# S4 mode tables made in the 16 slots of the token field, a sixteenth in each, with time on partitions

### What does this kernel compute?

```python
# token stage
h = gelu(conv1d(onehot, w1, b1, 3)); h = gelu(conv1d(h, w2, b2, 2))
ctx = sigmoid(conv1d(h, w3, b3, 1))[:, 0, :]
amps = emb[byte_sequence] * ctx[:, :, None]
for s in range(4):
    z = xd / (abs_w * multiscale_widths[s] + 1e-05)[..., None]
    basis = exp(-0.5 * z * z) * cos(phase[..., None] + 2 * pi * z)
    basis_total += basis * (amp_scale[..., None] * scale_weights[s] ** 2)
h = einsum('bsp,bsd->bpd', basis_total, amps)
# ... attention, FFN ...
# each of 4 S4 layers (64 channels h, 64 modes n)
dtA = (-exp(Alog) + 1j * Aim) * exp(log_dt)[:, None]
Cd = C * (exp(dtA) - 1.0) / A
vand = exp(dtA[:, :, None] * arange(L))
K = 2.0 * real(einsum('hn,hnl->hl', Cd, vand))      # y = causal convolution of u and K
# ... FFN
```

### Which lines change?

Mode tables are made in 16 units of 16 channels, one inside each field slot. Time now stands on partitions: rates and turns are written to DRAM once and broadcast to all partitions by DMA, unit by unit; the decay is one exponential of ScalarE whose scale is the partition's time, the turns one multiply-add of VectorE; so GpSimd does nothing here. A unit's table is stored as it is, transposed by 16 TensorE transposes between the slot's matmuls, evicted half by VectorE and half by ScalarE, stored, and used for its taps one slot later. The convolutions of all four batches run first, double-buffered, and the context row is turned to columns by TensorE instead of through DRAM. The ring of exponentials has 6 buffers instead of 4, the sine table is made slot by slot instead of batch by batch, and some input loads are issued from ScalarE's queue.

```diff
-RING = 4
+RING = 6
+XRING = 12
+TRING = 3
+UH = 16
+UNITS = NL * D // UH
# SyncE
+            def rates(u):
+                load(rb, dram(r_dram, u * UH * N, [[0, P], [1, UH * N]]), s["rb_in"])
+            def turns(u):
+                load(tb, dram(r_dram, NL * D * N + u * UH * N, [[0, P], [1, UH * N]]), s["tb_in"])
...
+            for n in range(SLOTS):
+                store_modes(n)
+                if n + 1 < UNITS:
+                    rates(n + 1)
+                if n + 2 < UNITS:
+                    sp.wait_ge(s["tm_done"], n + 2)
+                    turns(n + 2)
+                if n >= 1:
+                    store_turned(n - 1)
+                if n >= 2:
+                    store_taps(n - 2)
# GpSimd
-            def exponents(l, c):
...
-            def turned(l, c):
...
# ScalarE
+            def decays(u):
+                act.wait_ge(s["rb_in"], 16 * u + 16)
+                A(rb, rb, ACT.Exp, scale=cst[:, C_TC:C_TC + 1]).then_inc(s["ue_done"], 1)
+            def waves(u):
+                act.wait_ge(s["ph_ready"], u + 1)
+                A(vb[u % 2], vb[u % 2], ACT.Sin, scale=TWO_PI, bias=n3pi).then_inc(s["us_done"], 1)
...
             for n in range(SLOTS):
...
-                    A(ering[:, i % RING], xsq[b % 2][:, st], ACT.Exp,
+                    A(ering[:, i % RING], xsq[(NT * b + st) % XRING], ACT.Exp,
                       scale=tok[:, NT * b + st, 2 + sc:3 + sc]).then_inc(s["e_done"], 1)
-                    if sc == 1 and st == 1 and b:
+                    if st == 1 and n:
+                        turned_out(n - 1, 1)
+                    if st == 3 and sc == 1 and b:
                         field_out(b - 1)
-                if sc == 3 and b + 1 < B:
-                    tables(b + 1)
+                    if st == 4 and n:
+                        turned_out(n - 1, 3)
+                if n + 1 < UNITS:
+                    decays(n + 1)
+                    waves(n + 1)
+                act.wait_ge(s["tang_ready"], n + 1)
+                A(tab[n % TRING], tab[n % TRING], ACT.Sin, scale=TWO_PI, bias=n3pi).then_inc(s["t_done"], 1)
# TensorE
+            def mode_turn(u, g):
+                bank = 5 + g % 2
+                if g == 0:
+                    pe.wait_ge(s["v_ready"], u + 1)
...
+                if g == 3:
+                    pe.wait_ge(s["p_out_a"], 2 * u + 1)
+                for q in range(4):
+                    ins = pe.transpose(ps[:, bank, P * q:P * q + P],
+                                       vb[u % 2][:, 4 * g + q].rearrange("p k n -> p (k n)"), ident)
+                ins.then_inc(s["tr_ps"], 1)
...
             for n in range(SLOTS):
...
                 for st in range(NT):
...
+                    if st in (0, 1, 3, 4):
+                        mode_turn(n, (0, 1, 1, 2, 3)[st])
+                    if st == 2 and n + 1 < SLOTS:
...
+                        turns(n + 1, 0, 7)
+                    if st == 5:
+                        if n:
+                            embedded(n - 1)
+                        if n + 1 < SLOTS:
...
+                            turns(n + 1, 1, 7)
...
+                    if st == 6:
+                        if n:
+                            taps(n - 1)
# VectorE
+            def turned(u):
...
+                for k in range(2):
+                    ins = TS(vb_i[u % 2][:, :, k], tb, cst[:, C_TM:C_TM + 1], (0.75 - 0.25 * k) * 2.0 ** MANT,
+                             ALU.mult, ALU.add)
...
+                TS(vb_i[u % 2], vb_i[u % 2], (1 << MANT) - 1, ONE_BITS, ALU.bitwise_and, ALU.bitwise_or)\
+                    .then_inc(s["ph_ready"], 1)
+            def modes(u):
+                v.wait_ge(s["ue_done"], u + 1)
+                v.wait_ge(s["us_done"], u + 1)
+                TT(vb[u % 2], vb[u % 2], rb.rearrange("p h (a n) -> p h a n", a=1).broadcast_to([P, UH, 2, N]), ALU.mult)\
+                    .then_inc(s["v_ready"], 1)
...
             for n in range(SLOTS):
+                modes(n)
+                if n + 1 < UNITS:
+                    turned(n + 1)
...
+                turned_out(n, 0)
                 if n:
                     summed(n - 1)
...
+                turned_out(n, 2)
+                if n + 1 < SLOTS:
+                    weights(n + 1)
...
+                if n:
+                    taps_out(n - 1)
+                if b + 1 < B and sc == 2:
+                    digits(b + 1)
```

More of the change, by code:

```diff
@@ new lines, in tower_kernel @@
+        tab = [cut(TAB + L * j, L) for j in range(TRING)]
+        tab_i = [cut(TAB + L * j, L, dt=I32) for j in range(TRING)]
+        ering = cut(ER, RING, L)
+        hb = cut(HB, 2, L)
+        wts = [cut(WT + L * j, NT, 2, 64) for j in range(2)]
+        oneh = cut(ONEH, B * NT, 64)
+        vb = [cut(VB + 2048 * j, UH, 2, N) for j in range(2)]
+        vb_i = [cut(VB + 2048 * j, UH, 2, N, dt=I32) for j in range(2)]
+        flat4 = lambda t: t[:, :, :, :].rearrange("p a b c -> p (a b c)")
@@ new lines, in tower_kernel @@
+        pb = [flat4(xd)[:, 2048 * j:2048 * j + 2048].rearrange("p (h t) -> p h t", t=P) for j in range(2)]
+        xqf = flat4(xq)
+        rb = xqf[:, 0:1024].rearrange("p (h n) -> p h n", n=N)
+        tb = xqf[:, 1024:2048].rearrange("p (h n) -> p h n", n=N)
+        kst = xqf[:, 2048:3072].rearrange("p (k g t) -> p k g t", k=2, t=P)
+        coef = xqf[:, 3072:3072 + NL * D + 32]
+        skip = xqf[:, 3360:3424].rearrange("p (l g) -> p l g", l=NL)
+        zk = xqf[0:64, 3424:3552]
+        oh = [cut(ER + 1032 * j, 1032) for j in range(2)]
@@ L122, in tower_kernel @@
[L122 to L134, removed]
@@ L137, in tower_kernel @@
[L137 to L144, removed]
+        w3t = xqf[0:64, 3552:3555]
+        b1c, b2c, b3c = (xqf[:, 3556 + j:3557 + j] for j in range(3))
@@ L147, in tower_kernel @@
+        ldt, dtc = xqf[:, 3560:3562], xqf[:, 3562:3564]
+        assert o <= HB, o
+        xbs = flat4(xd)[:, 0:2064].bitcast(I32).rearrange("p (k c) -> p k c", k=2)
+        xb = [xbs[:, j] for j in range(2)]
+        w1r = flat4(xd)[:, 2064:2512]
+        w2r = flat4(xd)[0:64, 2512:3152]
+        row = cut(8192, 26, 2, N)
+        tin = cut(HB, 7, 2, 2, N)
         ampf = amp[:, :, :].rearrange("p t c -> p (t c)")
@@ L398, in _ @@
+            rates(0)
+            turns(0)
+            for i in range(2, B):
+                sp.wait_ge(s["oh_ready"], i - 1)
+                load_bytes(i)
+            sp.wait_ge(s["zk_ready"], 1)
             for l in range(NL):
                 load(k_dram[l][:, 0:P], zk, s["zk_stored"])
[L401 to L431, removed]
@@ L432, in _, with store_modes, store_turned @@
-            context(B - 1)
+            sp.wait_ge(s["tm_done"], 1)
+            turns(1)
+            def store_modes(u):
+                sp.wait_ge(s["v_ready"], u + 1)
+                load(v_dram[u // 4][:, (u % 4) * UH * P:(u % 4 + 1) * UH * P], vb[u % 2].rearrange("p h k n -> p (h k n)"),
+                     par["v_stored"][u % 2])
+            def store_turned(u):
+                sp.wait_ge(s["p_out_d"], 2 * u + 2)
+                sp.wait_ge(s["p_out_a"], 2 * u + 2)
+                load(p_dram[u // 4][:, (u % 4) * UH * P:(u % 4 + 1) * UH * P], pb[u % 2].rearrange("p h t -> p (h t)"),
+                     par["p_stored"][u % 2])
@@ L650, in _, with third_out @@
-            step(1)
-            with act.Fori(2, NL - 1) as i:
-                step(i)
-            step(NL - 1, True)
-            context_out(NL)
+            def third_out(i):
+                act.wait_ge(s["c3_ps"], i + 1)
+                for j in range(2):
+                    A(crow[i][64 * j:64 * j + 1, :], ps[64 * j:64 * j + 1, 6, :], ACT.Copy).then_inc(s["ctx_row"], 1)
+            first_out(0)
+            first_out(1)
+            second_out(0)
+            first_out(2)
+            third_out(0)
@@ L656, in _ @@
+            second_out(1)
+            first_out(3)
+            third_out(1)
+            second_out(2)
+            act.wait_ge(s["small_in"], 1)
+            A(ang, ang, ACT.Sin, scale=TWO_PI).then_inc(s["val_sin"], 1)
+            waves(0)
+            third_out(2)
+            second_out(3)
+            third_out(3)
             act.wait_ge(s["id_ready"], 1)
             A(idsig, elk[:, 66:67], ACT.Sigmoid).then_inc(s["small_out"], 1)
-            act.wait_ge(s["ctx_in"], 16 * B)
-            A(ctxp[:, :], ctxp[:, :], ACT.Sigmoid, bias=b3c).then_inc(s["small_out"], 1)
@@ new lines, in gathered, with second_conv @@
+            def gathered(i):
+                if i:
+                    pe.wait_ge(s["amp_out"], i)
+                else:
+                    pe.wait_ge(s["id_ready"], 1)
+                    pe.wait_ge(s["xt_out"], 1)
+                for t in range(NT):
+                    ins = mm(ps[:, 7, TOK * t:TOK * t + TOK], oh[i % 2][0:64, 3 + P * t:3 + P * t + P], gtab[0:64])
+                ins.then_inc(s["gat_ps"], 1)
+            def second_conv(i):
+                pe.wait_ge(s["h1_ready"], 2 * i + 2)
+                if i == 1:
```

(244 more changed lines are left out.)

580 lines of the change are left out of this document (188 added, 392 removed).

### Where does the old version spend its time?

One profiled execution on the slowest core, in us unless ns is written; L12 is line 12 of the kernel. 1 busy time (PEld: TensorE's weight loads), 2 busy tenths in 40 slices (PEclk: granted clock), 3 DMA queues, 4 the chain that ended last, 5 costly groups with the idle time before them and its releaser, 6 DMA issues. The chain is left out here.

```text
span 1381.1 us, 11876 instructions
## 1 busy us (share of the span) xinstructions
PE 902.0 (65%) x4560; PEld 424.7 (31%) x4560; DVE 775.0 (56%) x1092; ACT 464.4 (34%) x508; POOL 177.6 (13%) x69
## 2 busy tenths in 40 slices
PE   1004655658369898989589579444444446589998
PEld 1002333334023343434253233333324242222222
DVE  0887876764574545430554554776777774631232
ACT  0005345352245556566340213122222222312232
POOL 0615472720000000000000000102020200000000
PEclk9999876759679999999878779776767776665688
DMA  2203333334000000000200200845464600000000
GB/s 39 71 0 124 136 138 123 137 160 198 8 0 0 0 0 0 0 0 0 36 10 0 91 31 16 247 191 157 168 198 162 202 0 16 1 0 0 8 9 15
DMA packets 71154, 93.13 MB, mean 67 GB/s; under 512 B 30560, under 2 KB 65152, under 8 KB 65864
## 3 DMA queue, kind: packets, MB, share of 16 engines
q1 hardware_dynamic: 71112, 92.59, 20.0%
HBM read 57.70 MB, written 34.88 MB: 67 GB/s over the span
## 5 line engine op out<-in xcount | busy, mean ns | idle before, releaser
L844 PE MATMUL ps<-big 128*32 128x128 f32 (+8 forms) x1904 | 401.5, 507 | 71.4 <-POOL big L547 58.5
L844 PEld LDWEIGHTS ps<-big 128*32 128x32 f32 (+6 forms) x1904 | 151.9, 172 | 301.7 <-issue 254.7
L682 ACT ACTIVATE big<-big,amp 128x1024 f32<-128x1024 f32 x128 | 145.8, 1147 | 104.8 <-PE ps L844 104.6
L844 PE MATMUL ps<-big,xd 128*128 128x512 f32 x256 | 119.6, 621 | 24.6 <-DVE xd L1588 19.7
L844 PE MATMUL ps<-big,xq 128*128 128x512 f32 x256 | 118.5, 618 | 9.8 <-ACT big L682 9.8
L894 PE MATMUL ps<-cst,big 128*128 128x128 f32 x256 | 50.3, 358 | 103.2 <-DVE big L1491 54.9
L547 POOL TENSOR_TENSOR big<-xq,big 128x512 f32<-128x512 f32 x16 | 24.8, 1557 | 611.9 <-DVE xq L1845 611.9
L2005 DVE TENSOR_TENSOR big<-big,ps 128x512 f32<-128x512 f32 x64 | 43.6, 687 | 97.9 <-ACT big L817 97.4
L519 POOL TENSOR_TENSOR big<-big,cst 128x2048 f32<-128x2048 f32 x16 | 75.6, 4738 | 112.2 <-DVE big L1491 67.6
L817 ACT ACTIVATE big<-ps,big 128x512 f32<-128x512 f32 x64 | 43.8, 687 | 121.7 <-PE ps L844 121.6
L844 PEld LDWEIGHTS ps<-big,xd 128*128 128x128 f32 x256 | 49.0, 197 | 94.6 <-issue 71.7
(11 more groups left out here) (347 smaller groups left out, 1226.5 us busy)
## 6 DMA issues: line engine op xcount, KB each, us to landing
mode_tables<-big SPq DMA_DIRECT2D x16, 1024.0 KB, 4.1
big<-mode_tables_t SPq DMA_DIRECT2D x4, 4096.0 KB, 13.5
big<-mode_tables SPq DMA_DIRECT2D x4, 4096.0 KB, 12.4
big<-taps SPq DMA_DIRECT2D x4, 4096.0 KB, 26.4
mode_tables_t<-xd SPq DMA_DIRECT2D x8, 1024.0 KB, 4.4
mode_tables_t<-xq SPq DMA_DIRECT2D x8, 1024.0 KB, 4.2
pos<-_BS_continuous_positions SPq DMA_DIRECT2D x1, 2048.0 KB
big<-in_x SPq DMA_DIRECT2D x8, 256.0 KB, 6.0
```

The costliest lines, as they stand in the source:

```text
L682: A(ering[:, i % RING], xsq[b % 2][:, st], ACT.Exp, scale=tok[:, NT * b + st, 2 + sc:3 + sc]).then_inc(s["e_done"], 1)
L844: return pe.matmul(out, lhsT, rhs, start=start, stop=stop)
```

### How long did it take before?

| | |
|---|---|
| measured, median of 3 (range) | 1372.73 us (1372.22 to 1380.96) |
| the profiled execution's own time | 1382.91 us |
| its span in the profile | 1381.1 us |
| TensorE busy | 902.0 us (65%) |
| VectorE busy | 775.0 us (56%) |
| ScalarE busy | 464.4 us (34%) |
| GpSimd busy | 177.6 us (13%) |
| mean granted TensorE clock | 0.799 of full speed |

### What was expected?

It took TensorE to set the field's pace, with stalls from ScalarE's order: start about 115 us plus 424 us of field ends near 540 instead of 674, so 1372.7 - 134 + 5, about 1244 us, between 1185 and 1305 us.

### Faster or slower?

The kernel now needs 4.9% less time.

The changed kernel takes 1310.30 us (median of 4, 1303.83 to 1328.29) against 1376.06 us of the kernel before in the same comparison: a ratio of 0.9505, with a 95% interval of 0.9431 to 0.9578. It is faster by 66 us, about half of the 129 us forecast, and 5 us above the range.

The account below looks back on a forecast made before the run.

Parts of the forecast that it names:

- the stage of mode tables ahead of the field: Before the field: the change removes this serial stage; tables and convolutions together took about 398 us before.
- What stays ahead of the field: Before the field: loads, row arithmetic and convolutions of four batches remain, so the field starts at about 115 us.
- Which wait: In each slot, the fourth transpose group's eviction stands behind the next unit's decay and waves; the decay awaits a late broadcast.
- 3 to 5 us of stall a slot, so about 26.5 us: In each field slot: this stall on top of about 23 us of TensorE work, giving 424 us for the field.
- the way to a slower kernel: In the field: stalls drop TensorE's clock to 0.67, slots reach 39 us, kernel about 1440 us; chance of slower 0.04.
- TensorE's added work: In each slot: 16 transposes of about 4.5 us and taps of about 1.5 us raise 17.2 us to about 23 us.
- The prediction's 424 us: The field's whole length, at about 26.5 us a slot, ending near 540 us instead of 674.
- later loads of the attention weights: Behind the field: these loads give back about 5 us of the gain.

### Why was the prediction wrong on the size and right on the way?

The main cause: the stage of mode tables ahead of the field did go, but each field slot grew to 30.8 us because TensorE idles in it, above all for one eviction that ScalarE does too late. Of the field's 492.9 us, TensorE stood idle for 116.1 us ahead of the transposes, and behind the waits ran a few microseconds at half its clock. With one eviction moved ahead of the next unit's decay on ScalarE, and nothing else changed, the field fell from 490.0 to 367.4 us and the kernel from 1322.59 to 1191.92 us.

- **What stays ahead of the field: right.** The prediction put the field's start at about 115 us; the first exponential starts at 119.4 us.
- **Which wait: right.** It named the eviction behind the next unit's decay and waves, and the broadcast that is issued late. A slot's 16 transposes come in four groups, and the fourth waits 6.3 us for just that in the mean of 15 slots. With a second rate buffer alone the longest such wait fell to 3.4 us, and with the eviction moved alone it was gone although the broadcast still came 3.1 us late.
- **The step that failed: "3 to 5 us of stall a slot, so about 26.5 us".** The 26.5 us hold 3.5 us of stall a slot, 56 us in the field. TensorE waited 94.0 us for ScalarE's eviction alone, and 116.1 us ahead of the transposes in all. In one slot of the changed kernel's trace the decay waits 3.55 us for its broadcast, and then a chain of 9.5 us on ScalarE (190.60 to 200.08 us), of which two table loads are 2.6 us, ends with the eviction; TensorE had run out of work at 193.1 us. The prediction named nearly all of these pieces, but did not add them up in the order in which they run.
- **A second wait was left out.** In the slot before a new batch VectorE makes that batch's squares and digits (from which the sine arguments come) ahead of the product of the tables; TensorE waited 9.01 us for it once and 19.7 us in all. Making them earlier, where VectorE idles, took 24 us from the field of the changed kernel.
- **The clock was left out of the likely case.** I had it only as the way to a slower kernel, at 0.67 throughout. In the 10 us around a wait of 7.00 us the granted clock is 0.56, that is, most of it at 1.2 GHz instead of 2.4 GHz, and four matmul records behind the wait take 3.62 us instead of 1.88 us:

```profile
194.00:204.00 10.00, 3.87 (x8) 1.92 (x8) 0.00 (x0) 7.09 (x7) 0.00 (x0) 0.56 0.00 0
```

The Trainium skill, "TensorE: Matmul & The Clock Gate", section "Why this matters for your kernels", warns that an idle gap between bursts of matmuls brings the low clock back; the trace agrees. With the wait filled by idle matmuls the real ones behind it took 1.88 us, and a slot 2.5 us less in the last ten slots.
- **TensorE's added work was sized too large, and one part of it was left out.** I took 6 us a slot for transposes and taps, from busy times and weight loads added up. A group of four transposes holds the engine for 0.43 us (190.82 to 191.25), so 1.7 us a slot, and the taps for about 1.0 us. Weight loads run beside matmuls (the four of a group are 0.66 us by their records, more than the group takes), and adding them counted time twice. What I left out: the sine arguments of a slot were a pair of matmuls before, one behind the other in the program, and are two single ones now. The first three lines are from the kernel before, the others from a kernel with all three edits (the eviction moved, a second rate buffer, squares and digits made earlier), in which TensorE hardly waits:

```profile
415.24 1.13 PE L844 MATMUL ps<-amp,ampw 5*128 5x512 f32 x4
...
431.44 1.13 PE L844 MATMUL ps<-amp,ampw 5*128 5x512 f32 x4
432.50 5.42 PE L844 MATMUL ps<-big,xd 128*128 128x512 f32 x12
...
243.20 1.12 PE L816 MATMUL ps<-amp,ampw 5*128 5x512 f32 x2
244.25 1.98 PE L816 MATMUL ps<-big 128*128 128x512 f32 x4
...
251.49 1.12 PE L816 MATMUL ps<-amp,ampw 5*128 5x512 f32 x2
252.54 1.98 PE L816 MATMUL ps<-big 128*128 128x512 f32 x4
```

The pair held the engine for 1.06 us (431.44 to 432.50), and a single one holds it for 1.05 us (243.20 to 244.25, and again from 251.49), so the split costs about another 1 us a slot. Together that is 3.8 us. An ordinary slot took 16.2 us before (415.24 to 431.44; the 17.2 us were a mean with the longer slots at a change of batch) and takes 20.1 to 20.7 us with all three edits, where I had 23 us.

The sum of the changed field by these numbers is an estimate: 16 slots of about 20.7 us, the mean of 20.14, 20.65, 21.60 and 20.27 with all three edits, are 331 us; the waits are 116 us; 15 times 2.5 us of clock are 38 us. That is 485 of 492.9 us. The remaining 8 us were not followed up.

The prediction's 424 us are 16 times 23 us of work, 368 us, and 56 us of stall. Against that, the waits are 60 us more, the clock 38 us more, TensorE's work 37 us less, and 8 us are open: the 69 us by which the field was missed. Without an estimate: with all three edits, which leave the slots' work as it is, the field fell from 490.0 to 351.1 us, so the order and the late load had cost 139 us where the forecast allowed 56 us.

Behind the field the prediction added 5 us for later loads of the attention weights. No run shows that term: the time behind the field is 707 us in the kernel before and 692 to 720 us in the three traces of the changed kernel. The better order showed what the change can give: 1173.72 us, 0.859 of the kernel before (0.848 to 0.870).

### What carries over to other kernels?

When work is folded into a loop that one engine paces, sum the work on that engine, but then walk through each other engine's instruction order once and ask what stands ahead of the instruction that the pacing engine waits for; here the order cost 123 us and the added work about 4 us a slot. Put what releases the pacing engine first and what prepares the next round behind it. A late load behind such a release cost nothing here: a second buffer for the rates gave 53 us of field before the order was mended and nothing after.

### What did the runs show of the hardware that was not expected?

- Idle work can pay on TensorE: seven matmuls that compute nothing, in a 7 us wait, made ten slots 25.2 us shorter (287.0 against 312.2 us), because the granted clock stayed at its upper level: 1.00 behind a filled wait, 0.50 behind the same wait unfilled. It is a probe, not a remedy: over the whole field it gave 12 us, and taking the wait away gave 123 us.
- A change of ScalarE's function table cost its 1.28 us and almost nothing beside: the decay started at 190.60 us and took 1.15 us, the load began at 191.77 us and the sine at 193.06 us. The Trainium skill, "ScalarE: Activation LUTs", section "What ACT_TABLE_LOAD costs", adds some 1.38 us for draining to each switch; no such gap shows here, and the measured 1.28 us decides.
